# Two accumulating scatters under way within one expert, in the last stage of a four-block network

**Profile.** How to read it: one execution, slowest core, us unless ns; L and a number is a source line. 1 busy time by engine, 2 the same in 40 slices (tenths; PEclk the granted TensorE clock), 3 DMA queues, 4 the chain that set the end, 5 groups by cost and what they waited for, 6 DMA issues and landing times. The chain is left out here.

```text
span 3115.0 us, 34075 instructions
## 1 busy us (share of the span) xinstructions
PE 2766.7 (89%) x9569; PEld 1260.4 (40%) x9572; DVE 1408.5 (45%) x2607; ACT 773.3 (25%) x1190; POOL 1120.1 (36%) x801
## 2 busy tenths in 40 slices
PE   5888975799999887689999998988999999999994
PEld 2343431344444343233333334434555555544552
DVE  6999999432000232265666646312333333322331
ACT  4746553200000010134334332001111111111110
POOL 2777656143000031136646431771222222222222
PEclk8999999999999998889999998999999999999997
DMA  3333222310300599750474002755666556666553
GB/s 123 110 102 108 79 61 61 112 55 14 114 0 14 198 358 339 218 151 1 127 198 114 1 1 70 299 229 146 150 152 148 114 129 168 167 143 144 91 93 55
DMA packets 280806, 385.98 MB, mean 124 GB/s; under 512 B 48514, under 2 KB 165059, under 8 KB 280706
## 3 DMA queue, kind: packets, MB, share of 16 engines
q1 hardware_dynamic: 212434, 243.23, 24.7%
q0 software_dynamic: 45376, 97.18, 15.3%
q10 hardware_dynamic: 22896, 44.30, 4.7%
HBM read 237.10 MB, written 160.27 MB: 128 GB/s over the span
## 5 line engine op out<-in xcount | busy, mean ns | idle before, releaser
L1975 PE MATMUL e_psg<-e_wgu,e_xsT 128*128 x1272 | 579.0, 598 | 3.9 <-SPq L1818 1.9
L1845 POOL DMA_INDIRECT out_x<-e_yo,e_dest x159 | 246.5, 1550 | 751.8 <-DMA out_x<-e_yo,e_dest 623.0
L285 POOL TENSOR_TENSOR hc<-hs,bcst 128x1024 f32<-128x1024 f32 x128 | 300.7, 2349 | 180.3 <-DVE ps_b L505 171.1
L1975 PEld LDWEIGHTS e_psg<-e_wgu,e_xsT 128*128 128x128 f32 x1272 | 229.0, 190 | 235.7 <-issue 235.0
L630 PE MATMUL ps_y<-hc,ident 128*128 128x512 f32 x512 | 240.8, 608 | 88.5 <-POOL hc L285 88.2
L1991 PE MATMUL e_pso<-e_wd,e_hT 128*128 x636 | 299.9, 594 | 9.5 <-DVE e_hT L1919 9.5
L511 DVE TENSOR_TENSOR_SCAN hs<-dA,ps_b 128x1024 f32<-128x1024 f32 x128 | 292.6, 2286 | 7.5 <-ACT dA L415 3.3
L1924 DVE TENSOR_TENSOR e_h<-e_psg,e_sg 128x256 f32<-128x256 f32 x159 | 67.4, 424 | 435.7 <-ACT e_sg L1864 435.7
L1223 PE MATMUL r_ps_t<-r_wd,r_h 128*128 128x512 f32 x480 | 211.1, 600 | 8.9 <-DVE r_h L972 5.1
L1864 ACT ACTIVATE e_sg<-e_psg 128x256 f32<-128x256 f32 x159 | 60.9, 383 | 589.8 <-PE e_psg L1975 589.8
L415 ACT ACTIVATE dA<-dt,a_neg 128x511 f32<-128x511 f32 x256 | 165.2, 713 | 102.7 <-DVE hs L511 97.7
(11 more groups left out here) (413 smaller groups left out, 3652.6 us busy)
## 6 DMA issues: line engine op xcount, KB each, us to landing
e_xs<-slots_in ACTq DMA_DIRECT2D x159, 272.0 KB
slots_in<-zeros SPq DMA_DIRECT2D x160, 256.0 KB, 2.3
bcst<-bc_rows SPq DMA_DIRECT2D x128, 256.0 KB, 4.2
e_wgu<-in_wg SPq DMA_DIRECT2D x32, 512.0 KB, 4.9
e_wgu<-in_wu SPq DMA_DIRECT2D x32, 512.0 KB, 6.4
e_wd<-in_wd SPq DMA_DIRECT2D x32, 512.0 KB, 7.2
e_w<-in_wg SPq DMA_DIRECT2D x11, 1408.0 KB, 5.7
e_w<-in_wu SPq DMA_DIRECT2D x11, 1408.0 KB, 8.8
```

Of the source, the lines that this page charges most:

```text
L285: pool.tensor_tensor(hc[:, it % 2, half(h), :], hs[:, it % 2, half(h), :], bc(bcst[:, q, 1, :], 1, HB), ALU.mult).then_inc(sem["hc"], 1)
L1845: pool.indirect_dma_start(out[:, :], bass.IndirectOffsetOnAxis(dest[:, q, 0:1], 0), yo[:, q, :], None, bounds_check=T + P - 1, oob_is_err= ...
L1975: j = pe.matmul(ps_g[:, q % 2, :], xsT[:, q % 2, k, :], wgu[:, bass.ds(e % RING, 1), k, :], start=k == 0, stop=k == KH - 1)
```

**Timings so far.**

- timed runs: 3232.85 us median of 3 (3224.77 to 3236.53)
- span of the profiled execution: 3115.0 us
- TensorE over the span: 2766.7 us busy (89%)
- GpSimd over the span: 1120.1 us busy (36%)
- scatter-add `out_x<-e_yo,e_dest`: x159, first start 2126.9 us, last start 3105.6 us, mean 1550 ns on GpSimd
- its share of the chain that ended last: 5%
- granted TensorE clock, 2113 to 3071 us: 1.00 of full speed

**Reference program.**

```python
def _L1_ffn_ref(hidden_states, router_w, router_bias, w_gate, w_up, w_down, sw_gate, sw_up, sw_down):
    E, G, TKG, K = (32, 8, 4, 8)
    I, SI = (256, 512)
    ...
    flat_idx = top_k_index.reshape(-1)
    sort_idx = jnp.argsort(flat_idx)
    xs = jnp.repeat(x, K, axis=0)[sort_idx]
    group_sizes = jnp.bincount(flat_idx, length=E).astype(jnp.int32)
    gate = jax.lax.ragged_dot(xs, w_gate, group_sizes)
    up = jax.lax.ragged_dot(xs, w_up, group_sizes)
    down = jax.lax.ragged_dot(jax.nn.silu(gate) * up, w_down, group_sizes)
    unsort = jnp.argsort(sort_idx)
    routed = (down[unsort].reshape(T, K, H) * tkw[..., None]).sum(axis=1)
    shared = jax.nn.silu(x @ sw_gate) * (x @ sw_up) @ sw_down
    return (routed + shared).reshape(hidden_states.shape)
```

**Patch.** Scatter t now waits for scatter t-2 always, and for scatter t-1 only if tile t is of another expert than tile t-1. Two semaphores, one for even and one for odd tiles, count the landed ones. The value to wait for is made at the start of the stage from the tiles' expert numbers (two VectorE operations), and GpSimd reads it into a register ahead of each scatter but the first three. Since two tiles of one expert can both have padding, there are two sets of 128 spare rows, filled with zeros by one more store in the routing stage. `added` is counted up from the third scatter on, when scatter t-2 has landed.

```diff
@@ route_stage, sync @@
-                    sp.dma_start(out[T:T + P, :].rearrange("p (a z) -> p a z", z=P), bc(c["zeros"][:, :], 1, H // P))\
-                      .then_inc(sem["xout"], 16)
+                    for a in range(2):
+                        sp.dma_start(out[T + a * P:T + (a + 1) * P, :].rearrange("p (a z) -> p a z", z=P),
+                                     bc(c["zeros"][:, :], 1, H // P)).then_inc(sem["xout"], 16)
...
-                    sp.wait_ge(sem["xout"], 1 + 16 * (B + 1))
+                    sp.wait_ge(sem["xout"], 1 + 16 * (B + 2))
@@ expert_stage1 @@
-        spare_i = pl.sb("e1_sparei", [P, 1], I32)
-        spare1 = pl.sb("e1_spare1", [P, 1])
+        spare_i = pl.sb("e1_sparei", [P, 2], I32)
+        spare1 = pl.sb("e1_spare1", [P, 2])
...
+        apart = pl.sb("e1_apart", [1, NTILE1], I32)
+        after_i = pl.sb("e1_afteri", [1, NTILE1 + 1], I32)
+        after = pl.sb("e1_after", [1, NTILE1], I32)
...
-        sem["out"] = pl.sem0("e1_out")
+        out_of = (pl.sem0("e1_out0"), pl.sem0("e1_out1"))
@@ gpsimd @@
-                pool.iota(spare_i[:, :], [[1, 1]], base=T + 1, channel_multiplier=1).then_inc(sem["iota"], 1)
-
-                def add(t, q, first=False):
+                pool.iota(spare_i[:, :], [[P, 2]], base=T + 1, channel_multiplier=1).then_inc(sem["iota"], 1)
+                pool.iota(after_i[:, :], [[16, (NTILE1 + 1) // 2], [16, 2]], base=-16, channel_multiplier=0).then_inc(sem["iota"], 1)
+                pool.wait_ge(sem["after"], 1 + 1)
+
+                def add(t, q, turn):
+
+                    same = 8 * OUT * turn + 16 * (q // 2)
                     hold(pool, sem["yo"], 1 + t + 1, c["held"])
-                    if not first:
-                        hold(pool, sem["out"], 16 * t, c["held"])
+                    if isinstance(turn, int) and turn == 0 and q < 3:
+                        if q > 0:
+                            hold(pool, out_of[(q + 1) % 2], 16, c["held"])
+                    else:
+                        before = pool.value_load(after[0:1, bass.ds(t, 1)], min_val=16, max_val=16 * NTILE1)
+                        hold(pool, out_of[(q + 1) % 2], before, c["held"])
+                    if not (isinstance(turn, int) and turn == 0 and q < 2):
+                        hold(pool, out_of[q % 2], same, c["held"])
                         pool.sem_inc(sem["added"], 1)
                     pool.indirect_dma_start(out[:, :], bass.IndirectOffsetOnAxis(dest[:, q, 0:1], 0), yo[:, q, :], None,
-                                            bounds_check=T + P - 1, oob_is_err=True, compute_op=ALU.add)\
-                        .then_inc(sem["out"], 16)
+                                            bounds_check=T + 2 * P - 1, oob_is_err=True, compute_op=ALU.add)\
+                        .then_inc(out_of[q % 2], 16)
...
-                pool.wait_ge(sem["out"], 16 * NTILE1)
+                pool.wait_ge(out_of[0], 16 * (NTILE1 // 2 + 1))
+                pool.wait_ge(out_of[1], 16 * (NTILE1 // 2))
@@ vector @@
-                    dve.scalar_tensor_tensor(out=pad[:, q % 2, :], in0=row[:, H + 2 * K1:H + 2 * K1 + 1], scalar=0.0, in1=spare1[:, :],
+                    dve.scalar_tensor_tensor(out=pad[:, q % 2, :], in0=row[:, H + 2 * K1:H + 2 * K1 + 1], scalar=0.0, in1=spare1[:, q % 2:q % 2 + 1],
...
+                dve.wait_ge(sem["ids"], 1 + 16)
+                dve.tensor_tensor(apart[:, 1:], ids[:, 1:], ids[:, 0:NTILE1 - 1], ALU.not_equal).then_inc(sem["apart"], 1)
+                dve.wait_ge(sem["apart"], 1 + 1)
+                dve.scalar_tensor_tensor(out=after[:, 1:], in0=apart[:, 1:], scalar=16.0, in1=after_i[:, 1:NTILE1],
+                                         op0=ALU.mult, op1=ALU.add).then_inc(sem["after"], 1)
```

More of the change, by code:

```diff
@@ L1797, in expert_stage1 @@
         sem = {n: pl.sem("e1_" + n) for n in ("ids", "w0", "w1", "w2", "w3", "ready", "tr", "xsT", "gu", "sg", "h",
-                                              "htr", "hT", "down", "yo", "added", "preset", "iota", "named", "chosen", "dest")}
+                                              "htr", "hT", "down", "yo", "added", "preset", "iota", "named", "chosen", "dest",
+                                              "apart", "after")}
         landed = [sem[f"w{s}"] for s in range(RING)]
         rows_in = [pl.sem0(f"e1_rows{q}") for q in range(RING)]
-        sem["out"] = pl.sem0("e1_out")
+        out_of = (pl.sem0("e1_out0"), pl.sem0("e1_out1"))
+        assert NTILE1 % 2 == 1 and OUT % 2 == 0
         ROUNDS = -(-NTILE1 // RING)
@@ L1844, in add @@
                         pool.sem_inc(sem["added"], 1)
                     pool.indirect_dma_start(out[:, :], bass.IndirectOffsetOnAxis(dest[:, q, 0:1], 0), yo[:, q, :], None,
-                                            bounds_check=T + P - 1, oob_is_err=True, compute_op=ALU.add)\
-                        .then_inc(sem["out"], 16)
-                add(0, 0, first=True)
-                for q in range(1, OUT):
-                    add(q, q)
+                                            bounds_check=T + 2 * P - 1, oob_is_err=True, compute_op=ALU.add)\
@@ L1852, in _ @@
+                        .then_inc(out_of[q % 2], 16)
+                for q in range(OUT):
+                    add(q, q, 0)
                 with pool.Fori(1, TURNS - 1) as i:
                     for q in range(OUT):
-                        add(i * OUT + q, q)
-                for t in range((TURNS - 1) * OUT, NTILE1):
-                    add(t, t % OUT)
-                pool.wait_ge(sem["out"], 16 * NTILE1)
+                        add(i * OUT + q, q, i)
+                for q in range(REST):
+                    add((TURNS - 1) * OUT + q, q, TURNS - 1)
@@ L1948, in a_round @@
                         addressed(t, q)
-                dve.wait_ge(sem["iota"], 1 + 2)
+                dve.wait_ge(sem["iota"], 1 + 3)
                 dve.tensor_copy(slot1[:, :], slot_i[:, :]).then_inc(sem["preset"], 1)
                 dve.tensor_copy(spare1[:, :], spare_i[:, :]).then_inc(sem["preset"], 1)
+                dve.wait_ge(sem["ids"], 1 + 16)
[3 more added lines that the diff above has]
+                                         op0=ALU.mult, op1=ALU.add).then_inc(sem["after"], 1)
                 dve.wait_ge(sem["preset"], 1 + 2)
@@ L3093 @@
          for k, v in host.items()}
-    out = nc.dram_tensor("out_x", (T + P, H), F32, kind="ExternalOutput").ap()
+    out = nc.dram_tensor("out_x", (T + 2 * P, H), F32, kind="ExternalOutput").ap()
     program(nc, I, out)
```

**After the run.** The kernel needs nearly the same time, 0.44% less.

| | before | after |
|---|---|---|
| median of the timed runs | 3230.3 us (14 runs, 3220.6 to 3248.3) | 3216.6 us (14 runs, 3210.2 to 3225.0) |
| ratio | | 0.9956, 95% interval 0.9938 to 0.9974 |

The changed kernel is 14 us faster, a third of the 41 us forecast, and its time lies above the range given (3180 to 3208 us).

A forecast was written before the change was run, and what follows sets the result against it. TensorE was taken to set the pace through most of the stage, with the scatter chain nearly level and showing at the end. Saving 34 + 9 - 2 = 41 us gave 3192 us, range 3180 to 3208 us.

The forecast's parts named there:

- 34 us of tail: End of the experts' stage: with two scatters under way, the last starts right behind the last result, 34 us less.
- 9 us of holes on TensorE: One later stretch of the stage: TensorE has 9.7 us of holes, of which 9 us are given back.
- small costs: Register read and second wait, hidden except at the last scatter, wait values, one more store of zeros: about 2 us, guessed.
- What set the end before: Experts' stage before: TensorE sets the pace through most of it, busy 369.56 of 370 us; the scatters fall behind.
- Late hidden rows: TensorE's 9.5 us of waits for turned hidden rows, late when an unfinished scatter's buffer holds VectorE up.
- TensorE's pace elsewhere: TensorE at 5.9 us a tile; two scatters under way should keep well ahead of it.
- The strongest other side: Scatters don't really overlap; reads and waits add 0.2 us 158 times, 32 us more, 3265 us; slower: chance 0.03.

**Why the prediction was wrong.**

The forecast was 3192 us, 41 us less than before: 34 us of tail, 9 us of holes on TensorE, less 2 us of small costs. The time came down by 14 us.

- **The tail (the time behind TensorE's last product): right.** It was said that six scatters were waiting in line behind the last result, and that with two under way the last scatter would follow the last result at once. The tail went from 44.4 to 12.0 us, 32 us less. With the wait for each landing put back and all else of the change kept, it was 38.4 us and the kernel took 3251.9 us instead of 3216.6, so the overlap is the cause. "At once" is 1.7 us: GpSimd's register read, its waits and its address moves lie behind the result.
- **What set the end before: read too narrowly.** It was said that TensorE sets the pace through most of the stage and that the scatters fall behind. In the trace every scatter but the first two starts 0.93 to 2.31 us behind the landing of the one before it, so their chain was never without work and set the end of the stage. The 41 us are the distance between that end and the one TensorE alone would set, and the sum is not changed by it.
- **Late hidden rows: right.** It was said that TensorE's waits for the turned hidden rows, which come late when an unfinished scatter keeps a buffer, would go. The 9.5 us of such waits are gone from the trace.
- **The step that failed: TensorE's pace elsewhere was taken as fixed.** The sum had TensorE at 5.9 us a tile wherever it was the bound, and counted only what waits for a scatter. It gained holes in just those stretches: 299 and 294 products in 100 us at full clock, where it had done 304, and its part of the stage (up to its last product) went from 959.2 to 975.2 us instead of falling by 9.
- **The main cause of the missing gain** is that TensorE reads each tile's expert number from SBUF into a register ahead of the gate-and-up product, and that the read takes up to 0.99 us instead of 0.30 us when it starts 2 to 3 us behind the start of a scatter's issue, as the scatter's packets begin. Before, the serial scatters drifted against TensorE and 11 of 156 reads took over 0.4 us; with the overlap, most scatters start a fixed time behind their tile's result (120 of 159 at most 2.0 us behind it), and 86 of 156 did. The time lost between TensorE's weight loads ahead of that product rose from 10.4 to 33.6 us. These 23 us, less the 9.5 us saved, leave 2 of the 16 us that are assigned to no cause. Three shifts of the scatter show that the phase does it: issued 0.6 us sooner behind the result (median 1.20 instead of 1.82 us), the kernel took 3194.0 us; 0.5 us later (2.36 us), 3235.2 us; 2.2 us later (4.02 us), 3193.1 us. With the scatters left alone and TensorE's read moved, for three tiles of four, to where running products cover it, it took 3198.7 us.
- **The small costs.** About 2 us were put down for GpSimd's register read and second wait, for the work on the wait values and for one more store; the read was taken as hidden but at the last scatter. It takes 0.29 us in the median, and moved ahead of the wait for the result it lets the scatter start 0.6 us sooner. What it costs is where it puts the scatter: the move makes the time 3194 us, which is what had been forecast for the change as it stands.
- **The strongest other side** that was named, scatters that don't overlap, didn't happen: 28 of 158 scatters start within 4.9 us of the one before, 0 did before. Its other half, that the added read and wait lengthen a chain of scatters that still sets the end, by 0.2 us each and 32 us in all, is real where the chain is kept: with each scatter made to wait for the one before it, the step from scatter to scatter was 6.33 us instead of 6.19, 21 us over 158 steps, and the kernel was 27 us slower than before.

The Trainium skill, "SBUF — State Buffer", section "SBUF: two separate sides", says that engine accesses and DMA accesses to SBUF don't contend. For the products the trace agrees: a product of the down step has a median of 592 ns in both kernels. The sequencer's register reads of the same trace do slow down, from 0.30 to as much as 0.99 us, as the scatter's packets begin. The Trainium skill, "DMA: Bandwidth & Descriptors", section "Latency and other measured facts", gives `tensor_load` a floor of about 600 ns. For TensorE's read of one word from SBUF the trace has 296 ns as the shortest and 301 ns as the median in the kernel before, and there the measurement decides.

**What to carry to other kernels.**

When a change frees a periodic side task from its own chain, ask what it will lock to, and what on the bottleneck engine lies at that distance: drift hides a collision that a lock makes permanent. Look at the sequencer's reads into registers as at any other operand, and put them where queued work covers them. And try a small shift of the side task either way before judging such a change; here 0.5 to 0.6 us moved the time by 19 to 23 us.

**What the runs showed of the hardware.**

- A 4-byte read from SBUF into a register takes 0.30 us on TensorE's sequencer and 0.29 us on GpSimd's; 2.0 to 2.5 us behind the start of an accumulating scatter's issue it takes 0.75 to 0.88 us in the mean of a run, with single ones at 1.2 us, on both. TensorE's reads that start before 1.5 us or after 4 us are unaffected (0.32 us at most), though packets go on until about 4.5 us. Which part of the first packets slows it, and over which path, no run shows.
- Accumulating scatters of 128 rows of 2 KB, each waiting for the one before, started 6.19 us apart in the mean and 5.4 us apart at the least: 5.24 us to the landing in the mean, and 0.93 us from there to the next start. With two allowed, successive starts came as close as 2.36 us.
